# Four instead of two matmul groups of the next round placed around the last normalization of a round

## The edit

Ahead of `ln3_fire` of round 0 the kernel now emits groups 0 and 1 of the next round's stage A, and in its `mid_hook` the evacuations of 0 and 1 and then groups 2 and 3. The next round begins with the evacuations of 2 and 3 and goes on with group 4. The load of the second tile's x for the next round moves from the head of that round to a place ahead of the load of W_in. The entries in `P.extra` order the earlier writes of sut0 behind the readers of the buffer that lay there.

```diff
@@ emit_mega, head of the round
             if r > 0:
-                load_x0(1, xr[:, :, t0 + TT:t0 + 2 * TT])
                 wload("g", "gd", swout, wout_d, ["wsc_wo"], ["swout"])
@@
             else:
-                for _e in (0, 1):
+                for _e in (2, 3):
                     stage_A_evac(0, _e)
-                stage_A(0, emit_cast=False, es=range(2, NCH))
+                stage_A(0, emit_cast=False, es=range(4, NCH))
             stage_A(1)
@@ emit_mega, end of the round
                 load_x(0, xr[:, :, t1n:t1n + TT])
+                load_x(1, xr[:, :, t1n + TT:t1n + 2 * TT])
                 wload("q", "wd", swin, win_d, ["wsc_wi"], ["swin"])
-                stage_A(0, add_beta=False, es=[0], emit_evac=False)
-                ln3_fire(r, 1, mid_hook=lambda: stage_A(
-                    0, add_beta=False, es=[1], emit_cast=False,
-                    emit_evac=False))
+                for _e in range(4):
+                    P.extra.setdefault(f"su0_{_e}", set()).add("bfA0")
+                stage_A(0, add_beta=False, es=[0, 1], emit_evac=False)
+
+                def _mh():
+                    stage_A_evac(0, 0)
+                    stage_A_evac(0, 1)
+                    stage_A(0, add_beta=False, es=[2, 3], emit_cast=False,
+                            emit_evac=False)
+                ln3_fire(r, 1, mid_hook=_mh)
```

## The program it belongs to

```python
# x: (2, 8192, 1024); _layernorm without affine part
def _L0_attn_ref(x, ...):
    h = jnp.einsum('bsd,ed->bse', x, W_in) + b_in
    decay = jnp.exp(-jax.nn.softplus(log_A))
    # scan over the sequence: s = s * decay + B_p * h_t ;  y_t = C_p * s
    out = jnp.einsum('bse,fe->bsf', y, W_out) + b_out
    mu = out.mean(-1, keepdims=True)
    var = out.var(-1, keepdims=True)
    return (out - mu) * jax.lax.rsqrt(var + LN_EPS) * gamma + beta
def _L0_ffn_ref(h, ...):           # weights fake-quantized to 8 bits, plus LoRA of rank 16
    h = qat_lora_linear(h, W_fc, b_fc, A_fc, B_fc)        # 1024 -> 4096
    h = jax.nn.gelu(h, approximate=False)
    return qat_lora_linear(h, W_proj, b_proj, A_proj, B_proj)   # 4096 -> 1024
x = _layernorm(x + _L0_attn_ref(x, ...), axis=-1)
x = _layernorm(x + _L0_ffn_ref(x, ...), axis=-1)
```

## Where the time went without the edit

| | |
|---|---|
| time, median of 2 runs | 1235.84 us (1235.77 to 1235.91) |
| profiled execution | 1236.36 us, span 1234.6 us (slowest of 8 cores; 1222.1 to 1234.6) |
| busy, PE / DVE / ACT | 764.9 (62%) / 477.1 (39%) / 466.0 (38%) us |
| chain that ended last | PE 50%, DMA 18%, DVE 11%, ACT 9%, issue 5% |
| granted TensorE clock, 763 to 795 us | 0.98 |
| the same, 795 to 805 us | 0.84 |
| the same, 805 to 816 us | 0.57 |
| the same, 816 to 840 us | 0.93 |

### Profiler output for the unedited kernel

One profiled execution on the slowest core, in us unless ns is written; L12 is line 12 of the kernel. 1 busy time (PEld: TensorE's weight loads), 2 busy tenths in 40 slices (PEclk: granted clock), 3 DMA queues, 4 the chain that ended last, 5 costly groups with the idle time before them and its releaser, 6 DMA issues.

```text
span 1234.6 us, 9393 instructions; the slowest of 8 cores (1222.1 to 1234.6 us)
## 1 busy us (share of the span) xinstructions
PE 764.9 (62%) x3002; PEld 291.6 (24%) x3002; DVE 477.1 (39%) x401; ACT 466.0 (38%) x550; POOL 58.0 (5%) x93
## 2 busy tenths in 40 slices
PE   0010054035327565686899899859468689989982
PEld 0000010010013221232344334323123233433430
DVE  0650069845505707407313120374660523403043
ACT  0011299159715522441432423264245144142402
POOL 0000100012200000000000010000000000000000
PEclk9999999999999877798999999989779799999995
DMA  7943379712351250442271168043043324313201
GB/s 214 338 156 119 132 247 308 268 58 111 113 202 69 71 202 0 136 137 69 70 238 39 64 187 289 1 136 136 1 129 98 115 68 161 112 68 137 69 1 68
DMA packets 50579, 158.49 MB, mean 128 GB/s; under 512 B 2674, under 2 KB 2804, under 8 KB 48468
## 3 DMA queue, kind: packets, MB, share of 16 engines
q1 hardware_dynamic: 26980, 73.85, 18.0%
q0 software_dynamic: 18352, 73.57, 17.6%
q10 hardware_dynamic: 5200, 10.49, 2.6%
HBM read 128.70 MB, written 29.36 MB: 128 GB/s over the span
## 4 chain that ended last, share of the span: by engine, by line
PE 50%; DMA 18%; DVE 11%; ACT 9%; issue 5%; ACTq 4%; DVEq 2%; SPq 0%; POOLq 0%; POOL 0%
PE pW L132 23%; PE pA L132 12%; PE pB L132 11%; DMA wstg<-winT 5%; ACTq L131 4%; DMA wproje<-qbuf 3%; PE pst L132 3%; DMA wstg<-woutT 2%; DVEq L131 2%; ACT gsq L132 2%; DVE sot L132 2%; DVE sstb L132 2%; PE pbc L132 2%; DVE sxt L132 1%; DVE sz L132 1%
## 5 line engine op out<-in xcount | busy, mean ns | idle before, releaser
L132 PE MATMUL pW<-sbfA,swout 128*128 128x512 bf16 x256 | 67.2, 425 | 38.5 <-ACT sot L132 24.5
L132 DVE TENSOR_REDUCE samax<-wraw 128x1 f32<-128x1024 f32 (+1 forms) x40 | 74.4, 1859 | 43.0 <-DMA wraw<-wfcT 37.0
L132 DVE TENSOR_TENSOR pst<-pst,srow_ab 1x512 f32<-1x512 f32 x12 | 8.5, 705 | 205.9 <-PE pW L132 151.6
L132 PE MATMUL pA<-sbfA,swin 128*128 128x512 bf16 x160 | 47.6, 452 | 62.4 <-DMA swin<-wine 35.3
L132 ACT ACTIVATE wraw<-wraw,sscal 128x1024 f32<-128x1024 f32 (+1 forms) x40 | 66.6, 1665 | 31.1 <-DVE sscal L132 31.1
L132 DVE TENSOR_SCALAR qbuf<-wraw 128x1024 bf16<-128x1024 f32 (+1 forms) x40 | 40.6, 1014 | 95.4 <-ACT wraw L132 70.1
L132 DVE TENSOR_TENSOR gaf<-pW,gaf 128x512 f32<-128x512 f32 x16 | 11.1, 691 | 161.9 <-PE pW L132 161.9
L132 PE MATMUL pst<-sid,samax 128*1 128x128 f32 x2 | 0.7, 372 | 113.9 <-DVE samax L132 113.9
L132 ACT ACTIVATE sG<-pW,sbfc,sscal 128x512 bf16<-128x512 f32 x64 | 49.9, 780 | 56.1 <-PE pW L132 56.0
L132 ACT ACTIVATE wstgb<-wstg 128x1024 bf16<-128x1024 f32 x16 | 16.9, 1056 | 121.2 <-DMA wstg<-winT 76.4
L132 PE MATMUL pW<-sscr,s 128*128 128x512 bf16 x256 | 57.9, 379 | 0.0
(11 more groups left out here) (133 smaller groups left out, 1331.2 us busy)
## 6 DMA issues: line engine op xcount, KB each, us to landing
wraw<-wfcT SPq DMA_DIRECT2D x4, 4096.0 KB, 38.9
s<-wfce SPq DMA_DIRECT2D x8, 2048.0 KB, 8.0
wraw<-wprojT SPq DMA_DIRECT2D x6, 2048.0 KB, 15.4
gx<-wproje SPq DMA_DIRECT2D x6, 2048.0 KB, 9.7
gb<-wproje POOLq DMA_DIRECT2D x6, 2048.0 KB, 11.1
wfce<-qbuf POOLq DMA_DIRECT2D x8, 1024.0 KB, 9.1
wproje<-qbuf POOLq DMA_DIRECT2D x32, 256.0 KB, 2.4
gwin<-wfce SPq DMA_DIRECT2D x4, 2048.0 KB, 8.2
```

The source lines that it names most:

```text
L132: ins = getattr(eng, method)(*args, **kwargs)
```

## Expected

The prediction took the serial chain at the border of the two rounds as the bound, TensorE only filling gaps: 7.5 us added less 3.7 us for one removed pair, net +3.8 us, gives 1239.6 us; range 1234.5 to 1243.5.

## Measured

The kernel needs nearly the same time, 0.33% more.

The changed kernel takes 1241.39 us in the median of 16 executions, the kernel before 1236.23 us in 15 beside it on the same chip. The ratio is 1.0033, 95% interval 1.0019 to 1.0048: slower by about 4.1 us (0.0033 x 1236.23; interval 2.3 to 5.9). The ratios here leave out executions in which a die ran at a lower clock than the other; the medians don't.

A forecast was written before the change was run, and what follows sets the result against it.

The forecast's parts named there:

- group 1 delays the statistics by about 2 us: Round border: group 1, now ahead of the stat matmuls, directly follows group 0, takes 1.9 us; statistics about 2 us later.
- groups 2 and 3 delay the broadcasts by 5.4 us, 7.4 us in all: First broadcast waits behind groups 2 (about 3.5 us) and 3 (about 1.9): 5.4 us more, 7.4 with group 1's part.
- the beta adds start 7.5 us later: ScalarE at the border: beta adds start about 7.5 us later, evacuations 0 and 1 being replaced there by 2 and 3.
- one pair less behind the beta adds gives back 3.7 us: After the beta adds: one pair of matmul groups removed, 1.90 + 1.73 us, with the issue gap about 3.7 us.
- the work behind gives nothing back: Behind the border: work hangs on ScalarE's order, so nothing of the net +3.8 us is given back.
- the load changes nothing: x for the second tile only trades places with W_in; 46 us hold a second transfer, 8.7 to 16.9 us to landing.
- The strongest way to be not slower: Border: TensorE at full clock, groups 2 and 3 take 3.7 us, group 1 hides behind the square; leaves 1235.8 us.

## Looking back

### Why the prediction was right, and where its sum was off

The forecast was 1239.6 us, slower by 0.3% (3.8 us); measured are a ratio of 1.0033 and about 4.1 us. The direction, the place and the order of size hold. Two terms were off and nearly cancel, so that the time came out this close is partly luck. All stretches named here are medians of the 8 cores in one profiled execution of each kernel.

**The main cause.** At the border a serial chain sets the time: statistics, arithmetic on rows, broadcasts, then ScalarE's evacuations and beta adds. The change put TensorE work into that chain that had run beside it: group 1, which filled the hole behind the stat matmuls, went ahead of them, and groups 2 and 3, which ran under the eight beta adds (6.37 us), went in front of the broadcasts. What came back was one pair at the other end, 3.6 us. Net, the stretch from the border cast to stage C grew from 59.1 to 62.1 us. By this stretch group 1 decides the balance: with it alone put ahead of the statistics it took 61.0 us, and with it alone put back in the changed kernel 59.0 us, as before the change. The evacuations of groups 0 and 1 alone, moved ahead of the broadcasts, gave 57.9 us; groups 2 and 3 in front of the broadcasts use that up (59.0) as long as group 1 stays behind the statistics. With group 1 already ahead they cost 2.4 us (59.7 to 62.1). The ratios of these single parts don't confirm it by themselves: group 1 alone ahead gave 1.0016 (0.9995 to 1.0037), and group 1 put back 1.0019 (0.9997 to 1.0042), which fits the time of before as well as that of the whole change.

**Step: group 1 delays the statistics by about 2 us.** Measured 2.4 us at the first stat matmul (6.8 to 9.2) and 1.9 us at the broadcasts, with group 1 alone put ahead (14.8 to 16.7). Right.

**Step: groups 2 and 3 delay the broadcasts by 5.4 us, 7.4 us in all.** Measured 5.4 us with the load and the early evacuations but group 1 left in its place, and 7.9 us with the whole change. Right within 0.5 us: of the 7.9 us, 6.0 are groups 2 and 3 (with them taken out from in front of the broadcasts and the rest of the change left, the broadcasts start at 16.7 instead of 22.7 us), and in the chain of waits (core 1) group 3 took 2.49 us, where the sum had about 1.9.

**Step: the beta adds start 7.5 us later.** Measured 6.6 us, and this is the term that was mis-sized. The sum took the two broadcasts at their old length. But right behind the 16 matmuls of groups 2 and 3 they ran faster: from the first broadcast to the first beta add the kernel took 7.1 us before (21.9 - 14.8) and 5.8 us after (28.5 - 22.7). The windows of core 1 show the granted clock (PEclk), first in the broadcasts of before, then in groups 2 and 3 with the broadcasts after (stretch, its length, busy time of PE, PEld, DVE, ACT and POOL, PEclk, DMA share, GB/s):

```profile
805.10:811.40 6.30, 4.11 (x4) 0.98 (x4) 2.75 (x2) 1.78 (x4) 0.00 (x0) 0.50 0.00 0
```

```profile
810.80:821.20 10.40, 8.82 (x20) 2.63 (x20) 2.29 (x1) 1.70 (x4) 0.00 (x0) 0.66 0.00 0
```

Before, the broadcasts ran wholly at the lower level (0.50 of full speed, 1.2 of 2.4 GHz), after 3.35 us in which TensorE waited. After, the stretch had 0.66; the first broadcast ran at 1.00 and took 1.12 instead of 2.04 us, the second at about 0.6 and took 1.72 instead of 2.07. The Trainium skill, page "TensorE: Matmul & The Clock Gate", section "Wait — 56ns, not 53.3ns?", states that matmuls of 512 columns start 426.7 ns apart at the lower level and 215.7 ns at the full one. The trace agrees: the eight matmuls of group 2 took 3.57 us (446 ns each, the end of the last included), those of a later group in the kernel before 1.73 us in the chain (216 ns each).

**Step: one pair less behind the beta adds gives back 3.7 us.** Measured 3.6 us: from the first beta add to stage C 37.2 us before (59.07 - 21.89), 33.6 us after (62.08 - 28.52). Right. So the border costs 3.0 us (6.6 - 3.6), where the sum had 3.8.

**Step: the work behind gives nothing back.** Right, and it takes 0.9 us more (385.8 to 386.7 us from stage C to the end), with the same instructions in the same order. Nearly all of that arises at one place, in the second normalization of the next round's first tile, about 62 us behind the first matmul of stage C. The second broadcast there took 1.1 us on all eight cores before. After, it took 2.06 or 2.07 us on seven cores, which have 386.5 to 387.2 us to the end, and 1.11 us on the eighth, which has 385.3. On core 1, before and after:

```profile
911.10 1.11 PE L132 MATMUL pbc<-srow_ab,so1f 1*128 1x512 f32 x2 [0.90 <-ACT sab L132]
```

```profile
918.55 2.07 PE L132 MATMUL pbc<-srow_ab,so1f 1*128 1x512 f32 x2 [0.90 <-ACT sab L132]
```

The granted clock was 1.00 in the first of these and 0.50 in the second. So this cost, too, is TensorE's clock at a broadcast, in a place that the change doesn't touch; why it fell there is open. These 0.9 us fill what the sum had too much at the border: 3.0 + 0.9 = 3.9 us, where it had 3.8.

**Step: the load changes nothing.** Right: alone it gave a ratio of 0.9987 (0.9967 to 1.0008). In the changed kernel (core 1) W_in was issued at 754.35 and first used at 798.07.

**The strongest way to be not slower** was that TensorE holds its full clock and group 1 hides behind the square. Neither came: group 2 took 3.57 us after 5.15 us of idleness, and the square ended at 801.26 (797.66 + 3.60) while the statistics began at 803.31, behind group 1. Something near it came in another way when group 1 was put back: group 2 still took 3.53 us (core 1), but on six of eight cores both broadcasts took 1.1 us each, and by the stretch the border cost nothing.

### What to carry to other kernels

Work that fills the gaps of a serial chain is free only where the engine would have waited anyway: on an in-order engine, a filler must be over before the chain's next instruction is ready, or its rest is added to the chain. Before more filler is moved forward, look at what already hid it where it stood (here eight beta adds), and count what comes back only as what the other end really loses. And where a wait ends earlier without the end moving, look at the next engine's program order, which may hold the same work: with groups 2 and 3 put behind the broadcasts these came 6.0 us earlier, yet the beta adds started at 28.4 instead of 28.5 us, because the evacuations of groups 2 and 3 still stood ahead of them on ScalarE.

### What the runs showed of the hardware

- The costs of filler and of what follows it depend on each other through TensorE's clock. A broadcast of one row (two f32 matmul records of 512 columns) took 2.04 to 2.07 us at the lower level and 1.1 us at the full one, which the first broadcast had behind two matmul groups. With group 1 behind the statistics TensorE was idle for 3.3 us ahead of group 2, and on six of eight cores group 3 took 1.90 us; with group 1 ahead of them it was idle for 5.15 us and group 3 took 2.69 us (core 1). Moving group 1 cost 2.0 us alone, but 3.1 us together with groups 2 and 3 (59.0 to 62.1 us); the 1.9 us of group 1 in the chain, 0.6 us more for group 3 (2.49 instead of 1.90) and 0.6 us more for the second broadcast (1.72 instead of 1.11) add up to that (the clock's part on core 1).
- An idle spell of 2.31 us ahead of group 0 was followed by the lower clock on six cores (3.48 us for the group on core 1, at a granted clock of 0.54) and not on the other two (1.90 us on core 4), in one execution of the kernel before. On those two the first broadcast, too, took 1.09 instead of 2.04 us, and the stretch was 1.3 us shorter.
- A change of place for matmuls moved the clock elsewhere: 62 us behind the first matmul of the next stage C, in instructions that the two kernels share, a broadcast fell to the lower level on seven of eight cores and added 0.9 us.
